# First layer's attention: two float32r halves on two row halves of the array, in place of three bfloat16 parts

## The chip, the cores and the metric

The kernel runs on all 8 cores of one Trainium2 chip, as one program that every core executes on its share of the data. No core waits for another. The metric is the device time of the slowest core in microseconds (us). The engines are named as in the profile: PE is TensorE's matmul, PEld its weight load, DVE VectorE, ACT ScalarE, POOL GpSimd, and SP the queue of SyncE that issues DMAs.

## The reference

Four layers follow each other. In each, `x = x + s * g`, where `s` is an attention over the normalised `x` and `g` the SiLU of a small feed-forward net. The change touches only the attention of the first layer:

```
qkv = input_sequence @ w_qkv                      # input (2, 1024, 128), 16 heads of 8
q, k, v = jnp.split(qkv, 3, axis=-1)
q = q * SCALE                                     # 128 ** -0.5
scores = jnp.einsum('bhqd,bhkd->bhqk', q, k)      # 1024 x 1024 for each head
weights = jax.nn.softmax(scores, axis=-1)
ctx = jnp.einsum('bhqk,bhkd->bhqd', weights, v)
return ctx.transpose(0, 2, 1, 3).reshape(bs, sl, od) @ w_out
```

Each core computes this attention in full for one of the two sequences, all 16 heads of it, so it is the same work on each core. The other layers, whose code the change leaves as it is, make up the rest of the program.

## The kernel before, in words

The program is a row of blocks, and at the end of a block all engines wait for each other. Inside one, each engine runs its own list of instructions, in the order in which it was written, and waits on semaphores. Nothing is reordered by a scheduler.

The projection block of the first layer (`layer0`, from L1490) makes q and k transposed, 128 channels by 1024 positions, and v. Then q and k are each split into three bfloat16 parts (`Split`, L199 to L203 on DVE), whose products give the accuracy of float32. SP stores the parts to DRAM (L212), the block ends when they have landed, and only in the next block SP loads a head's stack back: 8 dimensions by 3 parts by 3 parts are 72 rows, for q and for k (L1156).

In `attention_twice_phase` (L1088) a step is one tile of 128 rows of one head; there are 16 x 8 = 128 of them. A tile of queries is multiplied with all 1024 keys in two products of 512 columns (L1231), and DVE takes the negative maximum of each row (L1310). A head's eight columns of maxima are split in four small steps by POOL, turned by PE (L1240), copied by ACT (L1367) and sent by a DMA (L1170) into three extra rows of the second query stack. Two heads later, counted in steps 16 steps later, the same scores are made again the other way round, keys on the partitions, with the maximum already subtracted by those three rows (75 rows, L1250); ACT takes the exponential (L1357), 512 columns at a time, and PE multiplies with the values (L1264), four products of 256 columns on four groups of 32 columns of the array. Per head ACT copies the sums out (L1362), PE turns them in four products (L1274), DVE adds the parts (L1318), inverts (L1322) and scales (L1326).

So a step on PE is: one turned product, two score products, the other turned product, four products with the values of the tile two steps earlier. The eight PSUM banks are: two pairs for the scores, one for each turned product, one for the sums, and one that the small turning products share. Ahead of the first turned product 9 filler products (`warm_up`, L1471) are issued. After the attention, `project_out_phase` starts at L1400.

## Time and profile before

| | us |
|---|---|
| three runs | 1111.22, 1115.16, 1119.27 |
| median | 1115.16 |
| the profiled execution | 1121.99 |
| its span, first to last instruction, slowest core | 1120.2 |
| first layer's projections, to the first scores | 19.3 to 39.8 |
| scores alone, 16 steps | 39.8 to 61.7 |
| both products, 112 steps | 61.7 to 240.4 |
| turned products alone, 16 steps, and the end | 240.4 to 265.4 |
| everything after the first layer's attention | 265.4 to 1120.2 |

The profiled execution took 1.8 us more than its own span, and 6.8 us more than the median of the three runs. The stages were read off core 3, the slowest; each line is a stretch between two instructions that the timeline shows. The attention of the first layer thus takes 226 us of the span. In the rows further down, "busy" is the time in which an engine ran an instruction, and the duration of a matmul contains the time that its results take through the array, so that the distance from one start to the next says what it costs and not its duration.

### The profile page before, as it was taken

How to read it: one execution, taken by the hardware profiler on the slowest of the kernel's cores; microseconds unless marked ns; L12 is line 12 of the kernel's file. 1: busy time of each engine (PE TensorE's matmuls, PEld its weight loads, DVE VectorE, ACT ScalarE, POOL GpSimd, SP SyncE). 2: the span in 40 equal slices, each digit the busy share in tenths (PEclk: the TensorE clock that was granted, in tenths of full speed). 3: DMA queues.
4: the chain of work that ended last, by engine and by line, in shares of the span. 5: the costliest groups of instructions: out<-in, count | busy, mean ns of one | idle time of the engine just before them, and what ended most of it. 6: DMA issues, size and time to landing. Idle time of an engine off the chain costs nothing. (4 is left out here: it accounts for less than half of the span.)

```text
span 1120.2 us, 18988 instructions; the slowest of 8 cores (1092.4 to 1120.2 us)
## 1 busy us (share of the span) xinstructions
PE 894.2 (80%) x7097; PEld 499.6 (45%) x7097; DVE 680.7 (61%) x1149; ACT 582.1 (52%) x1131; POOL 158.4 (14%) x340
## 2 busy tenths in 40 slices
PE   3599999998934469989999899999649636888858
PEld 2033333334422225556555555555436525666646
DVE  3777888851016274767567665752354556999964
ACT  2067787775213244767577666756323324444422
POOL 0100100000000200010000100001000006666710
PEclk9599999999976555999799998969779967999979
DMA  2211111102862575765667656631000032111100
GB/s 58 83 47 44 49 54 48 46 22 87 194 172 76 159 201 164 214 205 183 222 177 221 200 168 190 218 101 58 1 1 1 1 93 61 45 49 45 39 2 5
DMA packets 117179, 112.09 MB, mean 100 GB/s; under 512 B 20688, under 2 KB 104704, under 8 KB 117088
## 3 DMA queue, kind: packets, MB, share of 16 engines
q1 hardware_dynamic: 115024, 110.36, 33.4%
q8 instruction: 57, 0.93, 0.4%
q10 hardware_dynamic: 2064, 0.52, 0.2%
q14 instruction: 34, 0.28, 0.1%
HBM read 64.72 MB, written 45.91 MB: 99 GB/s over the span
## 5 line engine op out<-in xcount | busy, mean ns | idle before, releaser
L1310 DVE TENSOR_REDUCE l_att_negmax<-psum 128x1 f32<-128x1024 f32 x128 | 155.8, 1224 | 44.9 <-PE psum L1231 44.8
L1357 ACT ACTIVATE l_att_probsT<-psum 128x512 f32<-128x512 f32 x256 | 148.8, 597 | 46.1 <-PE psum L1250 44.4
L992 DVE TENSOR_REDUCE l_att_negmax<-psum 128x1 f32<-128x1024 f32 x128 | 156.7, 1224 | 4.4
L1036 ACT ACTIVATE l_att_probsT<-psum 128x512 f32<-128x512 f32 x172 | 103.0, 601 | 60.4 <-PE psum L883 56.1
L990 DVE TENSOR_TENSOR psum<-psum,l_att_bias 128x256 f32<-128x256 f32 (+1 forms) x128 | 53.1, 415 | 114.7 <-PE psum L862 91.1
L1250 PE MATMUL psum<-l_att_qb,l_att_kb 75*128 75x512 bf16 x256 | 97.5, 384 | 0.3
L1231 PE MATMUL psum<-l_att_ka,l_att_qa 72*128 72x512 bf16 x256 | 83.2, 409 | 14.9 <-DMA l_att_ka<-l_k_dram 12.8
L862 PE MATMUL psum<-l_att_k_last,l_att_q 72*128 72x512 bf16 (+4 forms) x208 | 66.0, 385 | 21.4 <-DMA l_att_k_last<-l_k_last_dram 21.4
L1264 PE MATMUL psum<-l_att_probsT,l_att_v 128*32 128x256 f32 x1024 | 81.6, 391 | 0.3 <-issue 0.2
L569 ACT ACTIVATE l_att_probs<-psum,l_att_negmax 128x1024 f32<-128x1024 f32 x32 | 35.7, 1115 | 75.1 <-DVE l_att_negmax L517 74.8
L878 PE MATMUL psum<-ident,l_att_windows 128*128 128x128 f32 x352 | 73.2, 300 | 1.3 <-ACT l_att_probsT L1036 1.0
L1048 ACT ACTIVATE l_att_windows<-psum,l_att_negmax 128x256 f32<-128x256 f32 (+1 forms) x128 | 59.2, 462 | 18.7 <-DVE l_att_negmax L992 18.7
L883 PE MATMUL psum<-l_att_q,l_att_k_last 75*64 75x128 bf16 (+4 forms) x240 | 67.7, 304 | 0.0
L883 PE MATMUL psum<-l_att_q,l_att_k_first 75*64 75x128 bf16 (+4 forms) x240 | 64.9, 294 | 0.0
L907 PE MATMUL psum<-l_att_probsT,l_att_v 128*32 128x256 f32 (+1 forms) x838 | 62.4, 400 | 0.0
L369 POOL TENSOR_TENSOR l_att_spun<-l_att_unit_rows,l_spin 128x514 f32<-128x514 f32 x32 | 37.5, 1190 | 175.6 <-ACT l_att_unit_rows L575 175.6
L431 PE MATMUL psum<-w_pos_table,l_att_chosen 128*128 128x256 f32 x192 | 54.7, 394 | 6.2 <-DVE l_att_chosen L497 6.2
L1063 ACT ACTIVATE l_att_bias_rows<-psum 128x512 f32<-128x512 f32 x64 | 38.3, 598 | 38.5 <-PE psum L938 38.4
L878 PEld LDWEIGHTS psum<-ident,l_att_windows 128*128 128x128 f32 x352 | 49.7, 155 | 17.4 <-issue 5.4
L497 DVE SCALAR_TENSOR_TENSOR l_att_chosen<-l_att_rot,w_before,l_att_chosen 128x256 f32<-128x256 f32 x48 | 48.6, 1065 | 13.0 <-ACT l_att_chosen L561 13.0
L1250 PEld LDWEIGHTS psum<-l_att_qb,l_att_kb 75*128 75x128 bf16 x256 | 24.5, 96 | 61.8 <-ACT l_att_probsT L1357 37.9
L862 PE MATMUL psum<-l_att_k_first,l_att_q 72*128 72x512 bf16 (+4 forms) x160 | 44.6, 329 | 8.8 <-ACT l_att_windows L1048 8.5
(377 smaller groups left out, 1573.8 us busy)
## 6 DMA issues: line engine op xcount, KB each, us to landing
l_bias_scratch<-l_att_bias_rows SPq DMA_DIRECT2D x16, 1024.0 KB, 10.3
l_att_bias<-l_bias_scratch SPq DMA_DIRECT2D x16, 1024.0 KB, 9.1
l_band_scratch<-l_att_windows SPq DMA_DIRECT2D x32, 512.0 KB, 5.7
l_att_band<-l_band_scratch SPq DMA_DIRECT2D x16, 1024.0 KB, 5.9
l_bias_scratch<-l_fill SPq DMA_DIRECT2D x2, 1536.0 KB, 8.5
l_band_scratch<-l_fill SPq DMA_DIRECT2D x2, 1536.0 KB, 16.8
l_att_qa<-l_q_dram SPq DMA_DIRECT2D x16, 144.0 KB
l_att_ka<-l_k_dram SPq DMA_DIRECT2D x16, 144.0 KB
```

The costliest lines, as they stand in the source:

```text
L862: last = nc.tensor.matmul(score_bank[n % 2][:, half, k0 - lo:k1 - lo], q[jq][0:STACK, u * P:(u + 1) * P], k[0:STACK, k0:k1], start=True, s ...
L878: done = nc.tensor.transpose(out[:, u * P - lo:(u + 1) * P - lo], rows[:, x0:x0 + P], c.ident[:, :])
L883: done = nc.tensor.matmul(out[keys, q0 - lo:q1 - lo], k, q[jq][:, q0:q1], start=True, stop=True)
L907: last = nc.tensor.matmul(out_bank[quad * QUAD:(quad + 1) * QUAD, at:at + q1 - q0], v[head % 2][:, m, tile, :], probsT[(n - t + tile) % NP ...
L992: nc.vector.tensor_reduce(negmax[head % 2][:, u:u + 1], flat, AX.X, ALU.max, negate=True).then_inc(maxed, 1)
L1036: nc.scalar.activation(probsT[n % NP][:, half * CH:(half + 1) * CH], turned_bank[half], ACT.Exp).then_inc(probs_ready[half], 1)
L1048: nc.scalar.activation(windows[head % NW][:, u, x0:x0 + w1 - w0], score_bank[n % 2].rearrange("p a n -> p (a n)")[:, w0:w1], ACT.Identity, ...
L1231: last = nc.tensor.matmul(score_bank[s % 2][:, h, :], qa[j][0:ROWS, u * P:(u + 1) * P], ka[j][0:ROWS, h * CH:(h + 1) * CH], start=True, st ...
L1250: nc.tensor.matmul(turned_bank[h], kb[j][:, t * P:(t + 1) * P], qb[j][:, h * CH:(h + 1) * CH], start=True, stop=True).then_inc(turned_read ...
L1264: done = nc.tensor.matmul(out_bank[x * QUAD:(x + 1) * QUAD, cols], v[j][:, t, :], probsT[s % NP][:, x * FOUR:(x + 1) * FOUR], start=(t == ...
L1310: nc.vector.tensor_reduce(negmax[j][:, u:u + 1], score_bank[s % 2].rearrange("p a n -> p (a n)"), AX.X, ALU.max, negate=True).then_inc(max ...
L1357: nc.scalar.activation(probsT[s % NP][:, h * CH:(h + 1) * CH], turned_bank[h], ACT.Exp).then_inc(probs_ready[h], 1)
```

## The change

The three bfloat16 parts become two float32r halves, a high and a low one. ACT writes the high one, DVE the low one, straight from PSUM (`high_step`, `low_step`). A head's stack has 8 x 2 x 2 = 32 rows and two more: zeros for the first product, the two halves of the maximum against ones for the turned one. Both stacks lie in one tile, rows 0 to 33 and rows 64 to 97, so that the two products read different row halves of the array. The accumulation in two halves of the output bank, and with it DVE's additions per head, are gone.

The stack of the first head comes straight from the halves in SBUF, by six DMAs of the projection block on SP's and ACT's queues, and POOL fills the constant rows in that block. The stores to DRAM move into the attention block, ahead of the load of head 1. The conversion of the feed-forward weights (five DVE instructions, in `weight_steps`) moves from the projection block into the last steps of the attention.

The lag between the scores of a tile and its turned product falls from 16 steps to 13. The maxima of a head are turned in the middle of the third step after its last tile, instead of at the end of the fourth, and two and a half steps are left before they are needed instead of four. The turned products of the first 512 queries take two banks by turns and the others one bank; the small turning products use one of the first two. 12 filler products stand ahead of the first scores, and two more in each of the first 15 steps.

```diff
...
+        self.high_made = c.sem(ctx, f"{tag}_high_made")
...
+    def high_step(self, side, g, src, scale):
+        dst = self.parts[side][0][:, g * CH:(g + 1) * CH]
+        self.nc.scalar.activation(dst, src, ACT.Copy, scale=scale).then_inc(self.high_made, 1)
+
+    def low_step(self, dve, side, g, src, scale):
+        cols = slice(g * CH, (g + 1) * CH)
+        dve.wait_ge(self.high_made, side * NC + g + 1)
+        self.nc.vector.scalar_tensor_tensor(self.parts[side][1][:, cols], src, scale, self.parts[side][0][:, cols].bitcast(F32),
+                                            ALU.mult, ALU.subtract).then_inc(self.low_made, 1)
...
+    FIRST_LOADS = 6
...
+        self.q, self.k = [[c.sb(ctx, f"{tag}_{s}{j}", [2 * QUAD + PAIR_ROWS + 2, S], F32R) for j in range(2)] for s in "qk"]
...
+    def first_query_steps(self, sp, halves):
+        for nq in range(2):
+            sp.wait_ge(halves.high_made if nq == 0 else halves.low_made, NC)
+            for y in range(2):
+                rows = slice(y * 2 * DH + nq, (y + 1) * 2 * DH, 2)
+                sp.dma_start(self.q[0][rows, :].bitcast(F32), halves.parts[0][nq][0:DH, :].bitcast(F32)).then_inc(self.loaded[0], 16)
+
+    def first_key_step(self, queue, halves, nk):
+        rows = slice(nk * 2 * DH, (nk + 1) * 2 * DH)
+        twice = halves.parts[1][nk][0:DH, :].bitcast(F32).rearrange("p (y s) -> p y s", y=1).broadcast_to([DH, 2, S])
+        queue.dma_start(self.k[0][rows, :].bitcast(F32), twice).then_inc(self.loaded[0], 16)
...
+    LAG = 13
+    MAX_STEP, OUT_STEP = UT + 2, UT + LAG + 3
+    ROWS = PAIR_ROWS
+    FULL = ROWS + 2
+    TURN = 2 * QUAD
     FOUR = S // 4
+    STACK_LOADS = 3
...
-        turned_bank = [c.psum[:, 4 + h, :] for h in range(2)]
+        early_bank = [c.psum[:, 4 + j, :] for j in range(2)]
+        late_bank = c.psum[:, 7, :]
         out_bank = c.psum[:, 6, :]
-        side_bank = c.psum[:, 7, :]
+
+        def turned_bank(n, h):
+
+            return late_bank if h else early_bank[n % 2]
+
+        max_bank = early_bank[(MAX_STEP - LAG - 1) % 2]
+        side_bank = early_bank[(OUT_STEP - LAG - 1) % 2]
...
+            def load(at, q_side, k_side, head, loaded):
+                for y in range(2):
+                    first = at + y * ROWS // 2
+                    sp.dma_start(q_side[first:first + ROWS // 2, :].bitcast(F32), query_pairs(q_dram, head)).then_inc(loaded, 16)
+                sp.dma_start(k_side[at:at + ROWS, :].bitcast(F32), key_pairs(k_dram, head)).then_inc(loaded, 16)
+
+            halves.store_steps(sp, (q_dram, k_dram))
+            sp.wait_ge(halves.stored, halves.store_count())
+            for head in range(HB + 1):
+                if head < HB:
+                    if head > 0:
+                        after(sp, scores_ready, UT * (head - 1))
+                        load(0, q[head % 2], k[head % 2], head, a_loaded[head % 2])
+                if head > 0:
+                    done = head - 1
+                    after(sp, turned_ready[1], UT * (done - 1))
+                    load(TURN, q[done % 2], k[done % 2], done, b_loaded[done % 2])
+                    sp.wait_ge(max_kept, done + 1)
+                    sp.dma_start(q[done % 2][TURN + ROWS:TURN + FULL, :].bitcast(F32), max_rows[:, :].bitcast(F32)).then_inc(rows_loaded, 16)
...
+            def scores(n, h):
+                head, u = divmod(n, UT)
+                j = head % 2
+                if u == 0 and h == 0:
+                    loads = STACK_LOADS * (head // 2) + (stacks.FIRST_LOADS if j == 0 else STACK_LOADS)
+                    pe.wait_ge(a_loaded[j], 16 * loads)
+                if h == 0:
...
+            def turn_max(head):
+                pe.wait_ge(max_split, 2 * (head + 1))
+                after(pe, probs_ready[0], min(MAX_STEP + UT * head - LAG, ALL))
+                nc.tensor.matmul(max_bank[0:2 * UT, 0:P], max_parts[:, :].bitcast(F32), c.ident[:, :], start=True, stop=True)\
+                    .then_inc(max_turned, 1)
+
+            def scores_turned(n, h):
+
+                head, t = divmod(n, UT)
+                j = head % 2
+                if t == 0 and h == 0:
+                    pe.wait_ge(b_loaded[j], 16 * STACK_LOADS * (head // 2 + 1))
+                    pe.wait_ge(rows_loaded, 16 * (head + 1))
+                after(pe, probs_ready[h], n if h else n - 1)
+                if h == 0:
+                    after(pe, max_kept, min((n + LAG - 1 - MAX_STEP) // UT + 1, HB))
+                    after(pe, head_done, min((n + LAG - 1 - OUT_STEP) // UT + 1, HB))
+                nc.tensor.matmul(turned_bank(n, h), k[j][TURN:TURN + FULL, t * P:(t + 1) * P],
+                                 q[j][TURN:TURN + FULL, h * CH:(h + 1) * CH], start=True, stop=True).then_inc(turned_ready[h], 1)
+
+            def weighted(n):
+
+                head, t = divmod(n, UT)
+                if t == 0:
+                    pe.wait_ge(v_ready, head + 1)
+                    after(pe, out_kept, head)
                 for h in range(2):
-                    last = nc.tensor.matmul(score_bank[s % 2][:, h, :], qa[j][0:ROWS, u * P:(u + 1) * P],
-                                            ka[j][0:ROWS, h * CH:(h + 1) * CH], start=True, stop=True)
-                last.then_inc(scores_ready, 1)
...
+            def turn_out(head):
...
-                pe.wait_ge(max_kept, min(head + 3, HB))
...
-                    last = nc.tensor.transpose(side_bank[:, k * P:(k + 1) * P], out_parts[j][:, k * P:(k + 1) * P], c.ident[:, :])
+                after(pe, probs_ready[0], min(OUT_STEP + UT * head - LAG, ALL))
+                for x in range(2):
...
+            warm_up(c, out_bank, 12)
+            for n in range(ALL + LAG + 5):
+                if 0 <= n - LAG < ALL:
+                    scores_turned(n - LAG, 0)
+                if n < ALL:
+                    scores(n, 0)
+                head = head_at(n, MAX_STEP)
+                if head is not None:
+                    turn_max(head)
+                head = head_at(n, OUT_STEP)
+                if head is not None:
+                    turn_out(head)
+                if 0 <= n - LAG < ALL:
+                    scores_turned(n - LAG, 1)
+                if n < ALL:
+                    scores(n, 1)
+                if n < LAG + 2:
+                    warm_up(c, out_bank, 2)
+                if 0 <= n - LAG - 2 < ALL:
+                    weighted(n - LAG - 2)
...
+            parts = side_bank[:, 0:FOUR].rearrange("p (k x d) -> p x k d", k=2, x=4)
+
+            def invert(head):
                 dve.wait_ge(out_turned, head + 1)
-                after(dve, head_done, head)
-                parts = side_bank.rearrange("p (r k h x) -> p h k x r", r=2, k=2, h=4)
...
-                nc.vector.reciprocal(recip[:, :], sums[:, :, DH]).then_inc(recip_done, 1)
+                nc.vector.reciprocal(recip[:, :].rearrange("p (x k z) -> p x k z", x=4, k=2), parts[:, :, :, DH:DH + 1]).then_inc(recip_done, 1)
 
             def scale(head):
                 dve.wait_ge(recip_done, head + 1)
-                nc.vector.tensor_tensor(heads_out[:, :, bass.ds(head * DH, DH)], sums[:, :, 0:DH],
-                                        recip[:, :].rearrange("p (u z) -> p u z", z=1).broadcast_to([P, UT, DH]),
...
+                if head is not None:
+                    invert(head)
+                    scale(head)
+                if n < ALL:
+                    top(n)
+                if n == ALL:
+                    late_steps(dve)
...
+            def exps(n, h):
+                if h == 0:
+                    after(act, pv_done, n - NP + 1)
+                act.wait_ge(turned_ready[h], n + 1)
+                nc.scalar.activation(probsT[n % NP][:, h * CH:(h + 1) * CH], turned_bank(n, h), ACT.Exp).then_inc(probs_ready[h], 1)
+
+            def keep_out(head):
                 act.wait_ge(pv_done, UT * (head + 1))
                 after(act, out_turned, head - 1)
-                nc.scalar.activation(out_parts[j][:, :], out_bank, ACT.Copy).then_inc(out_kept, 1)
...
+        made = c.sem(ctx, "l0_proj_made")
+        v_kept = c.sem(ctx, "l0_v_kept")
+        scales = float(P) ** -0.5, 1.0
+        with nc.Block() as block:
+            @block.gpsimd
+            def _(pool):
+                stacks.fill_steps(pool)
+
+            @block.sync
+            def _(sp):
+                stacks.first_query_steps(sp, halves)
+                sp.wait_ge(halves.low_made, 2 * NC)
+                stacks.first_key_step(sp, halves, 1)
```

On PE, one step in full flow before, with a small product after it; `l_att_ka`, `l_att_qa` are the first pair of stacks, `l_att_kb`, `l_att_qb` the second, and L1264 multiplies with the values:

```order
L1250 MATMUL psum<-l_att_qb,l_att_kb 128x512 [waits l0_att_probs_ready0]
L1231 MATMUL psum<-l_att_ka,l_att_qa 128x512 [waits l0_att_maxed]
L1231 MATMUL psum<-l_att_ka,l_att_qa 128x512
L1250 MATMUL psum<-l_att_qb,l_att_kb 128x512 [waits l0_att_probs_ready1]
L1264 MATMUL psum<-l_att_probsT,l_att_v 32x256 [waits l0_att_probs_ready0]
L1264 MATMUL psum<-l_att_probsT,l_att_v 32x256
L1264 MATMUL psum<-l_att_probsT,l_att_v 32x256 [waits l0_att_probs_ready1]
L1264 MATMUL psum<-l_att_probsT,l_att_v 32x256
L1240 MATMUL psum<-l_att_ident,l_att_max_parts 24x128 [waits l0_att_max_split]
```

The same place after the change; L1313 is the turned product, L1291 the scores, L1299 turns the maxima:

```order
L1313 MATMUL psum<-l_att_q,l_att_k 128x512 [waits l0_att_max_kept,l0_att_probs_ready0]
L1291 MATMUL psum<-l_att_k,l_att_q 128x512 [waits l0_att_maxed]
L1299 MATMUL psum<-ident,l_att_max_parts 16x128 [waits l0_att_probs_ready0,l0_att_max_split]
L1313 MATMUL psum<-l_att_q,l_att_k 128x512 [waits l0_att_probs_ready1]
L1291 MATMUL psum<-l_att_k,l_att_q 128x512
L1325 MATMUL psum<-l_att_probsT,l_att_v 32x256 [waits l0_att_probs_ready0]
L1325 MATMUL psum<-l_att_probsT,l_att_v 32x256
L1325 MATMUL psum<-l_att_probsT,l_att_v 32x256 [waits l0_att_probs_ready1]
L1325 MATMUL psum<-l_att_probsT,l_att_v 32x256
```

The turned products and the scores now alternate, so that neighbours lie on different row halves. The small product stands between the two pairs, once in eight steps, and the turned product of the next step waits until its result was copied out.

On SP's queue, the start of the attention block before and after the change; the DMAs into `l_att_q` and `l_att_k` from DRAM are the stacks:

```order
L212 DMA l_k_dram<-l_k_parts 128x1024 [waits l0_low_made]
L1490 UNCONDITIONAL_BRANCH [waits l0_parts_stored]
L1153 UNCONDITIONAL_BRANCH [waits barrier_Pool_Activation_PE_DVE_SP_release]
L1156 DMA l_att_qa<-l_q_dram 72x1x1024
L1156 DMA l_att_ka<-l_k_dram 72x1x1024
```

```order
L1163 DMA l_att_k<-l_k_low 16x1x1024 [waits l0_low_made]
L1532 UNCONDITIONAL_BRANCH
L1240 UNCONDITIONAL_BRANCH [waits barrier_Pool_Activation_PE_DVE_SP_release]
L249 DMA l_q_dram<-l_q_high 128x1024 [waits l0_high_made]
L249 DMA l_q_dram<-l_q_low 128x1024 [waits l0_low_made]
L249 DMA l_k_dram<-l_k_high 16x8x1024 [waits l0_high_made]
L249 DMA l_k_dram<-l_k_low 16x8x1024 [waits l0_low_made]
L1245 DMA l_att_q<-l_q_dram 16x1024 [waits l0_halves_stored]
L1245 DMA l_att_q<-l_q_dram 16x1024
L1246 DMA l_att_k<-l_k_dram 32x1x1024
```

The block's end no longer waits for the stores, and what waits for them now is the stack of head 1, which is due eight steps into the attention.

## Rows read from the trace of the kernel before

**Rows 1.** Windows of core 3: stretch, length, busy time by engine, PE clock, DMA.

```profile
39.80:61.70 21.90, 19.68 (x50) 6.05 (x51) 18.83 (x16) 1.55 (x2) 1.96 (x10) 0.51 0.14 41
61.70:240.40 178.70, 178.56 (x1397) 59.37 (x1396) 143.91 (x184) 141.41 (x251) 13.46 (x65) 1.00 0.15 45
240.40:265.40 25.00, 22.65 (x193) 7.56 (x189) 4.26 (x25) 19.14 (x37) 1.04 (x5) 1.00 0.04 13
400.00:510.00 110.00, 96.10 (x710) 54.14 (x711) 68.55 (x99) 66.21 (x136) 7.99 (x34) 0.75 0.64 185
```

**Rows 2.** Timeline, one step in full flow: start, length, engine, line, work.

```profile
70.26 0.39 PE L1250 MATMUL psum<-l_att_qb,l_att_kb 75*128 75x512 bf16 x1
70.49 0.60 PE L1231 MATMUL psum<-l_att_ka,l_att_qa 72*128 72x512 bf16 x2
70.92 0.38 PE L1250 MATMUL psum<-l_att_qb,l_att_kb 75*128 75x512 bf16 x1
71.23 0.64 PE L1264 MATMUL psum<-l_att_probsT,l_att_v 128*32 128x256 f32 x8
71.81 0.39 PE L1250 MATMUL psum<-l_att_qb,l_att_kb 75*128 75x512 bf16 x1
72.29 1.19 ACT L1357 ACTIVATE l_att_probsT<-psum 128x512 f32<-128x512 f32 x2 [0.35 <-PE psum L1250]
72.67 1.22 DVE L1310 TENSOR_REDUCE l_att_negmax<-psum 128x1 f32<-128x1024 f32 x1 [0.32 <-PE psum L1231]
```

**Rows 3.** Groups of instructions by line: busy us, mean ns, idle before.

```profile
L1322 DVE RECIPROCAL l_att_recip<-l_att_sums 128x8 f32<-128x8 f32 x15 | 2.9, 195 | 0.1
L1504 PEld LDWEIGHTS psum<-xnT,w_l_qkv 128*128 128x128 f32 x8 | 2.3, 305 | 4.3 <-issue 4.3
L1231 PEld LDWEIGHTS psum<-l_att_ka,l_att_qa 72*128 72x128 bf16 x256 | 24.4, 100 | 41.0 <-DMA l_att_ka<-l_k_dram 13.0 <-DVE l_att_negmax L1310 12.9 <-issue 1.7
```

**Rows 4.** Timeline, last steps with turned products alone, and the end.

```profile
258.94 0.76 PE L1250 MATMUL psum<-l_att_qb,l_att_kb 75*128 75x512 bf16 x2
260.21 0.66 PE L1274 MATMUL psum<-ident,l_att_out_parts 128*128 128x128 f32 x4
260.70 0.60 PE L1250 MATMUL psum<-l_att_qb,l_att_kb 75*128 75x512 bf16 x2
262.99 0.60 ACT L1362 ACTIVATE l_att_out_parts<-psum 128x512 f32<-128x512 f32 x1 [0.72 <-PE psum L1264]
264.33 0.50 DVE L1318 TENSOR_REDUCE l_att_sums<-psum 128x18 f32<-128x36 f32 x4 [2.44 <-PE psum L1274]
265.10 0.22 DVE L1326 TENSOR_TENSOR mixed<-l_att_sums,l_att_recip 128x64 f32<-128x64 f32 x1
```

**Rows 5.** Timeline, projection block to the first scores and their maxima.

```profile
25.93 0.61 ACT L1521 ACTIVATE l_k_parts<-psum 128x512 bf16<-128x512 f32 x1
33.29 0.93 SPq L1156 DMA_DIRECT2D l_att_qa<-l_q_dram  x1
40.92 18.90 DVE L1310 TENSOR_REDUCE l_att_negmax<-psum 128x1 f32<-128x1024 f32 x16 [8.12 <-PE psum L1231]
57.92 2.26 PEld L1471 LDWEIGHTS psum<-ident 128*128 128x128 f32 x9 [0.28 <-issue]
61.74 0.10 PEld L1250 LDWEIGHTS psum<-l_att_qb,l_att_kb 75*128 75x128 bf16 x1
```

**Rows 6.** DMA view, 20 to 60 us: issues, KB each, median us to landing.

```profile
l_q_dram<-l_q_parts SPq DMA_DIRECT2D x3, 256.0 KB, 2.9
```

**Rows 7.** Timeline, the last head's maxima: ACT's copy and SP's DMA.

```profile
245.87 0.25 ACT L1367 ACTIVATE l_att_max_rows<-psum 24x128 bf16<-24x128 f32 x1
246.14 0.73 SPq L1170 DMA_DIRECT2D l_att_qb<-l_att_max_rows  x1
```

**Rows 8.** Windows of core 3, the half microsecond in which that DMA moved.

```profile
247.50:248.00 0.50, 0.50 (x9) 0.16 (x8) 0.00 (x0) 0.50 (x2) 0.00 (x0) 1.00 0.06 12
```

**Rows 9.** Timeline, feed-forward net: float32 products of 512 columns, two records each.

```profile
279.28 13.90 PE L1600 MATMUL psum<-l_h,l_w 128*128 128x512 f32 x32
```

336 lines of the change are left out of this document (120 added, 216 removed).

## Prediction

> **What bounds the kernel now.** I read the windows by stage first, then one step of the timeline in the longest stage, then the groups of instructions for the shapes that are dear, then the two ends of the attention. Everything behind 265.4 us is untouched code and, as no core waits for another, only moves earlier. The windows give the attention's stages [rows 1]: 21.9 us for 16 steps of scores alone, 178.7 us for 112 steps with both products, 25.0 us for the rest. In the long stage PE is busy 178.56 of 178.70 us at a granted clock of 1.00, the 2.4 GHz level, while DVE has 143.91 and ACT 141.41. PE sets the end there, at 178.7 / 112 = 1.60 us a step, small products included.
>
> The step in the timeline [rows 2] splits that: first turned product at 70.26, two score products from 70.49, second turned product at 70.92, values from 71.23 to 71.81. So a product of 512 columns costs 0.22, the change to the values' shape 0.09 more (0.31 from the last turned product to the first with the values), the values 0.57. Together 4 x 0.22 + 0.09 + 0.57 = 1.54; a head's small products add the other 0.06 a step. ACT and DVE wait 0.35 and 0.32 us for PE in each step, so they set in when PE gets faster. In the first 16 steps DVE does, with 18.90 / 16 = 1.18 us for a maximum when nothing holds it [rows 5].
>
> **The change part by part.** All times are positions in the profiled execution.
>
> *Start.* ACT's last high half is ready at about 25.8: in its place the last bfloat16 copy starts at 25.93 [rows 5], and ACT now has one copy a chunk instead of two. DVE's low half follows, about 0.7, at 26.5. SP has by then four query DMAs behind it; its first could start with the queries' high half near 23.8 and each takes 0.8 to issue (0.93 for such a row [rows 5]), so the key's DMA is issued from 27.0 to 27.8. It lands 2.9 after its start [rows 6], at 29.9. The block ends at about 27.8; 0.5 for the barrier; PE then does 12 fillers. Nine took 3.8 us, mostly at the low clock (57.92 to 61.74 [rows 5], clock 0.51 in that stage [rows 1]), 0.42 each; at the high level half of that. So the fillers end between 30.9 and 33.4, and I take 30.9, since PE has just worked at the projections. First maximum at 31.6 instead of 40.92. POOL's fills lie in the projection block beside the work named; from 19.3 they have 8.5 us and cost nothing within them.
>
> *First 13 steps.* 13 x 1.18 = 15.3, DVE's pace. PE has two score products and two fillers, 2 x 0.22 + 2 x 0.21 = 0.86, under that at the high clock; at the low one 1.7, which would add 7 over the 13 steps. The stack of head 1 now waits for the stores: SP starts them at 28.3, four at 0.93, then they have to land (2.9), then three loads at 0.8 and 2.9 again: 28.3 + 3.7 + 2.9 + 2.4 + 2.9 = 40.2, and the stack is due at 31 + 8 x 1.18 = 40.4. The stores are 512 KB instead of 256, so I take 1 us of stall, between 0 and 3. Step 13 begins at 31.6 + 15.3 + 1 = 47.9.
>
> *Steps 13 to 127, 115 of them.* The row for a float32r product doesn't exist here. The nearest are the bfloat16 product of 512 columns, 0.22 [rows 2], and the float32 one, 13.90 / 32 for a record and two records a product, 0.87 [rows 9]. I take 0.22: two halves in four combinations stand for one float32 number, so each holds about half of its digits, as a bfloat16 part holds a third, and it is the product of whole float32 numbers that needs the 0.87. That is an inference from the code and no measurement, so 0.87 keeps a chance below. Then, do the two row halves run side by side? The row for that is the values' product: four products of 256 columns on four column groups, eight records, go through in 0.57 [rows 2], where in single file they would take 4 x 0.87 / 2 = 1.74. Groups of the array do work at once here. If a pair costs 0.22, PE needs 2 x 0.22 + 0.09 + 0.57 = 1.10, and per head a small product, two transposes (0.66 for four [rows 4]) and the broken pairs, about 0.9, or 0.11 a step: 1.21. DVE needs 1.18 and per head an inversion and a scaling, 0.20 and 0.22 [rows 3, 4]: 1.23. ACT needs 2 x 0.54 and per head about 0.6: 1.16. Three engines within 0.07 of each other, coupled through single banks, don't run at the slowest one's pace. The nearest row for that coupling is the stage of turned products alone, where scores cost nothing: it began at 240.4 [rows 1], its sixteenth pair at 260.70, so 20.3 us for 15 steps, 1.35, and a step between two heads' small products took 1.27 (258.94 to 260.21 [rows 4]). With DVE added and the wait for the scaling ahead of a bank's reuse (one step in eight, up to 0.45), but two transposes fewer a head, I take 1.31, from 1.23 (DVE alone) to 1.60 (PE as now). 115 x 1.31 = 150.7; step 128 begins at 198.6.
>
> The new wait on the maxima fits: from ACT's copy at 245.87 to the DMA's movement before 248.00 [rows 7, 8] are 2.1 us, with 0.4 to 0.9 for PE and ACT ahead of it 3.0, and two and a half steps are 3.3.
>
> The page "TensorEngine Tiling (Array Packing)" of the Trainium skill, section "Tiling Modes", says that changing the mode, and not only the tile, drains the engine. The 0.09 in the row agrees. By it each small product between the pairs costs two changes more, an estimate of 0.2 a head and kind, 16 x 2 x 0.2 = 6 us; the 0.9 a head above holds most of it.
>
> *Last 13 steps and the end.* 13 x 1.26 = 16.4, to 215.0. The end took 265.32 - 260.70 - 1.26 = 3.4; the copy of the sums is half as wide (0.60 now [rows 4]), two transposes and the four additions (0.50 [rows 4]) are gone: 2.4. End at 217.4. The weights' conversions, 2.9 us of DVE, stand where DVE has only two instructions a head; were they not hidden, 2.9 would come back.
>
> *Sum.* 265.3 - 217.4 = 47.9 saved: 9.3 at the start, 4.5 by the shorter first stage (16.3 against 20.8 from the first maximum on), 28.0 in the long one (150.7 against 178.7, with 3 steps more), 6.2 at the end (18.8 against 25.0). The profiled execution would be 1121.99 - 47.9 = 1074.1. It stands 6.8 over the median of the runs, so the forecast is 1067.
>
> **The rivals.**
>
> 1. *The row halves don't overlap*, or the weight loads show. Then PE stays at 1.60 and the gain is 47.9 - 115 x 0.29 = 14.5: 1100. For it: each product brings its own weights, a float32 load of 128 columns took 0.305 against 0.100 in bfloat16 [rows 3], and four of the long ones in a step would be 1.2. Against it: loads run beside products in every row here. 0.15.
>
> 2. *Several passes, slower than before.* If float32r goes as float32, a pair costs 0.87 even when overlapped: 2 x 0.87 + 0.66 + 0.11 = 2.51 a step, 115 x 1.20 = 138 more than forecast. The first 13 steps, with 2 x 0.87 + 0.42 on PE, take 1.0 more each, the last 13 1.1 more: 27. Together 1067 + 165 = 1232. The loss begins where a step costs 1.31 + 47.9 / 115 = 1.73, that is a pair over 0.48. For it: the only 4-byte product in the trace runs so. 0.07.
>
> 3. *The clock falls.* PE would have gaps now. In the next layer, with PE busy 96 of 110 us, the granted clock is 0.75 [rows 1], half of the time at 1.2 GHz. At that level a step is 2.2, so the mean pace is 1.64 and the time 1067 + 38 = 1105. Against it: the stage of turned products alone kept 1.00 with PE busy 22.65 of 25.00 us [rows 1], which is about what I expect of the new stage. 0.05.
>
> 4. *The engines hold each other up more than in the stage of turned products alone*, a pace of 1.45: 1067 + 115 x 0.14 = 1083. It is the upper part of the main case and has its chance within it.
>
> The page "TensorE: Matmul & The Clock Gate" of the Trainium skill, Part 3, gives 3.07 times for four row tiles of 32 rows, hence an estimate of 1.5 to 2 for two halves; a pair would be 0.22 to 0.29, PE at most at 1.35 a step, and the time by that at most 1072. No row here shows row groups at work together.
>
> **How the numbers follow.** The main case (pairs overlap, one pass, high clock) has 0.73 and its own range is 1055 (1.23 a step, start as forecast, 3 for the runs' spread) to 1086 (1.45, and 3 at the start). The first rival, 1090 to 1106, has 0.15, the second 0.07, the third 0.05. The range that holds 8 in 10 takes the main case and most of the first rival: 1053 to 1102. Over 1% faster is under 1104 (1% is about what a measurement of this kernel can tell from no change): 0.73, 0.12 of the first rival and 0.02 of the third make 0.87. Within 1%: 0.03 and 0.02 of the same two, 0.05. Slower: the second and 0.01 of the third, 0.08.
>
> **What would show it.** First maximum near 31.6, and PE's clock at 1.00 behind it. In the long stage: starts of L1313 and L1291 in a pair a few hundredths apart (overlap) or 0.22 apart (rival 1) or 0.87 (rival 2); DVE busy over 90% of the stage, steps of 1.31, the releaser of PE's waits DVE's maxima and ACT's exponentials. One small product per eight steps with a step up to 0.45 longer behind the sums. No wait on DMA but for the stack of head 1. The last step near 215 and the untouched rest, from the out projection on, at 854.8 us as before. The prediction is wrong if the pair costs more than 0.3, if the clock isn't 1.00, or if a bank's wait pushes all three engines above 1.45.

## The result

The changed kernel takes 1228.55 us (median of 4 runs, 1215.89 to 1229.91), the kernel before 1116.53 (4 runs, 1111.22 to 1119.27). The ratio is 1.0999, with a 95% interval of 1.0924 to 1.1073. It is 10% slower, where 4% faster was forecast. Some executions of any kernel here take some per cent longer, with the cores of one die at a lower clock than the others; all ratios leave them out.

The windows of core 3, the slowest, answer to [rows 1]; columns as there.

```profile
31.00:36.00 5.00, 5.00 (x23) 3.18 (x24) 4.03 (x4) 0.00 (x0) 0.00 (x0) 0.98 0.78 272
36.00:60.00 24.00, 24.00 (x66) 14.62 (x66) 12.55 (x11) 2.64 (x4) 0.57 (x3) 0.50 0.16 45
100.00:200.00 100.00, 96.78 (x512) 31.42 (x504) 52.03 (x51) 47.04 (x91) 2.85 (x15) 0.50 0.09 28
338.00:373.00 35.00, 33.72 (x164) 11.05 (x160) 4.28 (x10) 16.25 (x31) 0.57 (x3) 0.50 0.00 1
```

The PE clock, the third number from the end, is what stands out. Before, it stood at 1.00 through the long stage. Now it falls at 36 us, in the fifth step of scores, to 0.50, the 1.2 GHz level, and stays there to the end of the attention. PE was busy by the records when it fell: 5.00 of 5.00 us in the first window and 24.00 of 24.00 in the second. The other cores fell at 35 (core 7), 41 to 43 (1, 2 and 5), 64 (0 and 4) and 101 us. Core 6 was the last:

```profile
36.00:60.00 24.00, 24.00 (x158) 12.75 (x156) 21.29 (x19) 10.83 (x20) 1.15 (x6) 1.00 0.20 59
60.00:95.00 35.00, 32.51 (x286) 12.85 (x278) 28.60 (x29) 26.11 (x52) 1.72 (x9) 1.00 0.13 39
120.00:200.00 80.00, 77.40 (x408) 24.96 (x408) 41.61 (x41) 37.73 (x73) 2.48 (x13) 0.50 0.10 28
```

The view of the cores (span, mean clock) shows that the time goes with the clock:

```profile
core 3: 1228.1 us, clock 0.744
core 6: 1171.9 us, clock 0.796
```

One step of core 3 at the low clock, in the timeline, answers to [rows 2]:

```profile
120.25 0.79 PE L1313 MATMUL psum<-l_att_q,l_att_k 34*128 34x512 f32 x1
120.26 0.79 PE L1291 MATMUL psum<-l_att_k,l_att_q 34*128 34x512 f32 x1
120.85 0.62 PE L1313 MATMUL psum<-l_att_q,l_att_k 34*128 34x512 f32 x1
120.85 0.62 PE L1291 MATMUL psum<-l_att_k,l_att_q 34*128 34x512 f32 x1
121.55 1.23 DVE L1364 TENSOR_REDUCE l_att_negmax<-psum 128x1 f32<-128x1024 f32 x1 [0.94 <-PE psum L1291]
122.12 1.08 PE L1325 MATMUL psum<-l_att_probsT,l_att_v 128*32 128x256 f32 x8 [0.64 <-issue]
```

The two products of a pair start within 0.01 us of each other, so the row halves do run side by side. This step takes 2.16 us (119.39 to 121.55 between two maxima), and DVE waits 0.94 for PE in it. With the steps that carry a head's small products the mean is higher: the maxima of core 3 from 100 to 200 us are busy for 49.86 us, which at 1.225 each is 40.7 of them, 2.46 us a step. The groups of the profile's page sum the waits up: DVE idles 128.1 us ahead of its maxima, ACT 169.5 ahead of its exponentials.

```profile
L1364 DVE TENSOR_REDUCE l_att_negmax<-psum 128x1 f32<-128x1024 f32 x128 | 156.8, 1225 | 128.1 <-PE psum L1291 127.9
L1396 ACT ACTIVATE l_att_probsT<-psum 128x512 f32<-128x512 f32 x256 | 144.2, 597 | 169.5 <-PE psum L1313 169.5
```

The ends of the attention on core 3, beside [rows 5] and [rows 4]: first maximum at 31.75, last scaling at 374.72.

```profile
31.75 1.23 DVE L1364 TENSOR_REDUCE l_att_negmax<-psum 128x1 f32<-128x1024 f32 x1 [6.28 <-PE psum L1291]
374.72 0.23 DVE L1375 TENSOR_TENSOR mixed<-psum,l_att_recip 128x64 f32<-128x64 f32 x1
```

The rest of the span, 1228.1 - 375.0 = 853.1, is the 854.8 of before. All of the loss lies between 31.75 and 375 us.

### The profile page after: what moved, and what is told of

It is laid out like the page before. It is cut to its first block and busy times, and to the rows that moved or that the text cites. A ratio compares the mean times of both kernels' runs of the same rounds, so it can differ in the third digit from the quotient of the medians.

```text
span 1228.1 us, 19134 instructions; the slowest of 8 cores (1171.9 to 1228.1 us)
## 1 busy us (share of the span) xinstructions
PE 1016.9 (83%) x7147; PEld 549.1 (45%) x7147; DVE 673.6 (55%) x1083; ACT 568.6 (46%) x1127; POOL 154.4 (13%) x310
## 5 line engine op out<-in xcount | busy, mean ns | idle before, releaser
L1364 DVE TENSOR_REDUCE l_att_negmax<-psum 128x1 f32<-128x1024 f32 x128 | 156.8, 1225 | 128.1 <-PE psum L1291 127.9
L1396 ACT ACTIVATE l_att_probsT<-psum 128x512 f32<-128x512 f32 x256 | 144.2, 597 | 169.5 <-PE psum L1313 169.5
L1313 PE MATMUL psum<-l_att_q,l_att_k 34*128 34x512 f32 x256 | 167.0, 728 | 0.0
L1291 PE MATMUL psum<-l_att_k,l_att_q 34*128 34x512 f32 x256 | 164.0, 717 | 0.5 <-DMA l_att_k<-l_k_low 0.5
L1042 DVE TENSOR_REDUCE l_att_negmax<-psum 128x1 f32<-128x1024 f32 x128 | 156.8, 1225 | 4.4
L1325 PE MATMUL psum<-l_att_probsT,l_att_v 128*32 128x256 f32 x1024 | 137.8, 633 | 9.6 <-issue 9.6
L1086 ACT ACTIVATE l_att_probsT<-psum 128x512 f32<-128x512 f32 x172 | 103.3, 603 | 58.1 <-PE psum L933 53.8
L1313 PEld LDWEIGHTS psum<-l_att_q,l_att_k 34*128 34x128 f32 x256 | 66.1, 304 | 113.1 <-issue 60.4
L1291 PEld LDWEIGHTS psum<-l_att_k,l_att_q 34*128 34x128 f32 x256 | 64.7, 298 | 3.5 <-issue 2.4
L1325 PEld LDWEIGHTS psum<-l_att_probsT,l_att_v 128*32 128x32 f32 x1024 | 26.4, 139 | 86.7 <-issue 79.9
```

Source lines behind the costliest of these rows:

```text
L1042: nc.vector.tensor_reduce(negmax[head % 2][:, u:u + 1], flat, AX.X, ALU.max, negate=True).then_inc(maxed, 1)
L1086: nc.scalar.activation(probsT[n % NP][:, half * CH:(half + 1) * CH], turned_bank[half], ACT.Exp).then_inc(probs_ready[half], 1)
L1291: done = nc.tensor.matmul(score_bank[n % 2][:, h, :], q[j][0:FULL, u * P:(u + 1) * P], k[j][0:FULL, h * CH:(h + 1) * CH], start=True, stop ...
L1313: nc.tensor.matmul(turned_bank(n, h), k[j][TURN:TURN + FULL, t * P:(t + 1) * P], q[j][TURN:TURN + FULL, h * CH:(h + 1) * CH], start=True, ...
L1325: done = nc.tensor.matmul(out_bank[x * QUAD:(x + 1) * QUAD, 0:FOUR], v[head % 2][:, t, :], probsT[n % NP][:, x * FOUR:(x + 1) * FOUR], sta ...
L1364: nc.vector.tensor_reduce(negmax[head % 2][:, u:u + 1], score_bank[n % 2].rearrange("p a n -> p (a n)"), AX.X, ALU.max, negate=True).then_ ...
```

## The experiments

All are the changed kernel with an edit; most were run once, and the timed ones are named below. Three theories at the start: PE has too little to do once its products run side by side (A); the kind float32r lets the clock fall (B); 34 of 128 rows do (C).

### First set: kind, rows, side by side

`x1_bf16`: the halves, stacks and maxima rows in bfloat16. This kernel's halves carry fewer digits than float32r ones.

```diff
...
-        self.q, self.k = [[c.sb(ctx, f"{tag}_{s}{j}", [2 * QUAD + PAIR_ROWS + 2, S], F32R) for j in range(2)] for s in "qk"]
+        self.q, self.k = [[c.sb(ctx, f"{tag}_{s}{j}", [2 * QUAD + PAIR_ROWS + 2, S], BF16) for j in range(2)] for s in "qk"]
...
```

> The changed kernel with its halves in bfloat16 instead of float32r, in the same rows, banks and order (the halves then carry fewer digits, so the scores are less exact). Theory A, side by side: two products of 34 rows at once leave too little of the time with products in it for the clock to be held, whatever the kind; then as the change, clock 0.50 in the long stage, steps of 2.4 us, about 1225. Theory B, the kind: float32r products don't hold the clock as bfloat16 ones do; then clock 1.00, steps of 1.3, about 1070. Theory C, rows: products of 34 rows out of 128 don't hold it; then as A.

`x2_serial`: the turned stacks in tiles of their own, on the same row half.

```diff
...
-    TURN = 2 * QUAD
+    TURN = 0
...
+        qt, kt = stacks.qt, stacks.kt
...
```

> The changed kernel with the turned stacks in tiles of their own on rows 0 to 33, so that all four float32r products of a step use the same row half and run one after the other. Theory A (side by side leaves too little time with products): clock 1.00, steps of 1.6 as before the change, about 1100. Theories B (kind) and C (rows): clock 0.50, and a step is 4 x 0.43 + 1.0 + waits, about 2.9, so 1229 + 115 x 0.6 = about 1300.

`x3_rows64`: each product reads all 64 rows of its half; the 30 more hold zeros.

```diff
...
-                done = nc.tensor.matmul(score_bank[n % 2][:, h, :], q[j][0:FULL, u * P:(u + 1) * P],
-                                        k[j][0:FULL, h * CH:(h + 1) * CH], start=True, stop=True)
+                done = nc.tensor.matmul(score_bank[n % 2][:, h, :], q[j][0:2 * QUAD, u * P:(u + 1) * P],
+                                        k[j][0:2 * QUAD, h * CH:(h + 1) * CH], start=True, stop=True)
...
-                nc.tensor.matmul(turned_bank(n, h), k[j][TURN:TURN + FULL, t * P:(t + 1) * P],
-                                 q[j][TURN:TURN + FULL, h * CH:(h + 1) * CH], start=True, stop=True).then_inc(turned_ready[h], 1)
+                nc.tensor.matmul(turned_bank(n, h), k[j][TURN:P, t * P:(t + 1) * P],
+                                 q[j][TURN:P, h * CH:(h + 1) * CH], start=True, stop=True).then_inc(turned_ready[h], 1)
...
```

> The changed kernel with each product over all 64 rows of its row half, the 30 rows behind the stack being zero. The work of PE in time is the same. Theory C (rows), if a zero row counts: clock 1.00 and about 1070. Theories A and B: as the change, clock 0.50, 1229.

`x4_dense`: one more product of bfloat16, 128 rows, 128 columns, 512 values, in each step that has a turned product.

```diff
...
+                if h == 0:
+                    thin = c.xnT[:, :].bitcast(BF16)
+                    for _ in range(1):
+                        nc.tensor.matmul(turned_bank(n, 0), thin[:, 1:2 * P:2], thin[:, 1:2 * CH:2], start=True, stop=True)
...
```

> The changed kernel with one more bfloat16 product per step, 128 rows by 128 by 512 columns of real data into the bank of the turned product that follows (0.22 us of PE at the high clock), written over afterwards. Theory A: more time with products, 1.1 us of 1.3 instead of 0.9, so the clock may hold: steps of 1.3 to 1.4, about 1080. Theories B and C: a full product of the kind that held the clock before may do it too. If none of it holds the clock: steps of 2.4 + 0.43 = 2.8, about 1280.

Measured, beside 1110.74 for the kernel before: 1086.44, 1306.19, 1103.22, and 1288.41 as the median of three (1286.60 to 1292.52). Windows of PE alone (busy, clock). Core 3 in bfloat16:

```profile
36.00:60.00 24.00, 23.21 (x175) 1.00 0.09 25
100.00:200.00 100.00, 93.59 (x891) 1.00 0.09 25
```

Core 3 with the float32r products in single file:

```profile
36.00:60.00 24.00, 24.00 (x74) 0.61 0.17 45
100.00:200.00 100.00, 100.00 (x388) 0.50 0.07 21
```

Core 0 with 64 rows:

```profile
60.00:100.00 40.00, 37.49 (x330) 1.00 0.17 50
100.00:200.00 100.00, 93.64 (x812) 1.00 0.16 46
```

Theory A is out: in single file PE has no gap at all, and the clock is 0.50. What remains is kind and rows together: 34 rows of bfloat16 hold 1.00 on all cores, and so do 64 rows of float32r on six cores (the other two, 2 and 3, stood at 0.81). At 64 rows the clock came out as theory C expected, but not the time, 1103 instead of about 1070: float32r has a slower step at 1.00 too, as is shown further down.

The dense product of `x4_dense` stands only in steps with a turned product, from step 13 on. Five cores had fallen before theirs began. Core 2 fell at 42 us and issued its first dense product at 54.88:

```profile
36.00:41.00 5.00, 5.00 (x24) 1.00 0.26 75
44.00:60.00 16.00, 16.00 (x47) 0.50 0.11 33
```

These five stayed at 0.50 to the end of the attention, so one dense product a step did not bring the clock back. The three cores that were still at 1.00 at step 13 (0, 1 and 7, whose first dense product stands between 47 and 50 us) kept it to 241 us at least, where no core of the change itself kept it past 101. Even so the product is no remedy: its 127 steps took 222.2 us on core 0, at 1.00 throughout, against 192.3 for the kernel with 48 rows below. In its two other runs none and two of the cores have spans under 1150 us (three have here), so how many hold the clock changes from run to run.

### Second set: by how much, and is it a state

`x5_bf16_serial`: `x1_bf16` and `x2_serial` together. `x6_bf16_nofill`: `x1_bf16` without the two fillers (`warm_up`, products of 128x128 float32) in each of the first 15 steps. `x7_burst`: the change with 48 of the dense bfloat16 products ahead of three turned products. `x8_rows48`: float32r with 48 rows in each half.

```diff
...
-                if n < LAG + 2:
-                    warm_up(c, out_bank, 2)
...
+                if h == 0 and n in (27, 59, 91):
+                    for _ in range(48):
+                        nc.tensor.matmul(turned_bank(n, 0), thin[:, 1:2 * P:2], thin[:, 1:2 * CH:2], start=True, stop=True)
...
-                done = nc.tensor.matmul(score_bank[n % 2][:, h, :], q[j][0:FULL, u * P:(u + 1) * P],
-                                        k[j][0:FULL, h * CH:(h + 1) * CH], start=True, stop=True)
+                done = nc.tensor.matmul(score_bank[n % 2][:, h, :], q[j][0:48, u * P:(u + 1) * P],
+                                        k[j][0:48, h * CH:(h + 1) * CH], start=True, stop=True)
...
```

> The bf16 halves of the first experiment, but with the turned stack in tiles of its own on the same row half as the other, so that its 34-row products run one after another. Two questions. Pace at the high clock: with the halves side by side one step took 1.24 to 1.37 us (127 steps in 173.5 us). Serial, a step holds four products 0.22 apart (0.87) and the values' 0.57, 1.44 us, so the maxima should span about 183 to 190 us and the run take about 1097 to 1105. If the row halves bought nothing, it takes 1086 again. Clock: theory K (the float32r kind in itself is what the clock falls with) expects clock 1.00 throughout. Theory R (what counts is rows in use per unit of time, and 34 rows of bf16 side by side are just enough) expects 0.50 in much of the stage and about 1250.

> The bf16 halves without the two dense products in each of the first 15 steps. If these products are what keeps the clock up while PE has only scores to do, the granted clock falls to 0.50 after the first maximum (31 us), and either comes back once values join (1110 or so) or stays (1200 and more). If they are not needed, the clock stays at 1.00 and the time is 1086 or a microsecond or two less.

> The change itself with 48 dense bf16 products (128 rows, 128 columns, 512 values each) put ahead of one turned product in steps 27, 59 and 91, some 10 us at the high clock and 21 at the low. It asks whether the low clock is a state that the chip has only fallen into (theory H) or what it grants to this mix of work (theory M). Both expect the clock to rise in or behind each burst. H expects it to stay at 1.00 behind a burst for the rest of the stage, with time about 1150. M expects it to fall back to 0.50 within some tens of microseconds behind each, with about 1220 to 1260.

> The change with 48 rows in each row half instead of 34 (the added 14 hold zeros) and float32r kept. With 34 rows the clock stood at 0.50, with 64 at 1.00 on six cores. If the rows in use decide by degrees, some cores hold 1.00 and some fall, or all fall later than with 34 (36 to 95 us), with about 1110 to 1200. If the kind were all and 64 rows only just over a sharp edge, all are at 0.50 and the time is 1220 to 1240.

Measured, beside 1116.23: 1249.89, 1189.59, 1228.13, and for `x8_rows48` 1123.30 and 1123.58.

In single file the bfloat16 products lose the clock too, on every core, between 60 and 150 us. So float32r is not needed for the fall. Core 1, which fell last:

```profile
60.00:100.00 40.00, 38.74 (x297) 1.00 0.08 21
150.00:200.00 50.00, 50.00 (x211) 0.50 0.04 11
```

It also gives the worth of the row halves at the high clock. On core 1 the 16 steps from the 25th maximum to the 41st took 27.0 us (65.74 to 92.74), 1.69 a step. With the same products side by side, on core 3 of `x1_bf16`, they took 22.6 us (61.39 to 84.03), 1.41 a step.

Without the fillers of the opening, PE was busy 2.53 of 5.00 us from 31 to 36, and the clock fell right behind, on all cores, and stayed low up to 300 us, though from step 15 on this is the very mix of work that held 1.00 in `x1_bf16`. Core 3:

```profile
31.00:36.00 5.00, 2.53 (x10) 0.97 0.30 82
100.00:200.00 100.00, 96.18 (x564) 0.50 0.06 16
```

So with 34 rows of bfloat16 this mix kept the clock that it found in each of these two runs. With float32r it does not keep the high one. In `x7_burst` each burst brought 1.00 on the core, and it fell again some tens of us later. Core 0 around the second burst (its first brought 1.00 from 100 us on):

```profile
130.00:140.00 10.00, 9.16 (x80) 1.00 0.08 23
150.00:160.00 10.00, 10.00 (x56) 0.50 0.20 53
170.00:180.00 10.00, 10.00 (x59) 1.00 0.00 0
220.00:230.00 10.00, 10.00 (x60) 0.50 0.19 56
```

With 48 rows the clock was 1.00 on all eight cores from 36 to 220 us in the profiled run. Fourteen added rows of zeros keep the clock up. The time of these two runs, 1123, is still over the 1116.23 of the kernel before; ten more runs follow below.

### Third set: what it is worth, timed

`x9_bf16_rows48`: bfloat16 and 48 rows. `x10_bf16_timed` and `x11_rows48_timed`: `x1_bf16` and `x8_rows48` again. `x12_lag16`: `x9_bf16_rows48` with `LAG = 16`. They had 4, 5, 10 and 4 runs.

> bf16 halves and 48 rows in each row half (14 of zeros). Both theories of the clock that are left (rows in use per time; or rows and kind) expect 1.00 through the whole stage on every core, since either of the two steps away from the change did that alone. Pace: if the float32r kind costs the 0.15 to 0.17 us a step by which 48 and 64 rows of float32r are behind bf16 (1.51 to 1.54 against 1.37), the maxima span 173 to 175 us here, and the run takes 1083 to 1090, a ratio of 0.97 to 0.98. If instead more rows cost the pace, they span 190 us or more and the run takes about 1100.

> The first experiment's kernel (bf16 halves, 34 rows) once more, timed. One run of it took 1086 with the clock at 1.00 on all cores, while the same 34 rows serial, or without the early dense products, fell to 0.50. If it stands well clear of the edge, all runs are at 1083 to 1090. If it stands near the edge, some runs have cores at 0.50 and take 1150 to 1200.

> float32r with 48 rows, timed: its one look was disturbed by a lower clock on one die behind the attention. The clock in the attention should be 1.00 on every core in every run. By its undisturbed cores (spans 1070 to 1104) the fast runs should take 1092 to 1105, a ratio of 0.98 to 0.99: this is what the change's own form is worth once the clock holds. If rows were not the cause and the one look was luck, some runs are at 1200.

> bf16, 48 rows, with the turned pass 16 steps behind the maxima instead of 13. The prediction priced the shorter lag at three turned-only steps of about 1.26 us at the end, 3.8 us less. So this kernel should take 3 to 5 us more than the one with 13. If the end of the attention is hidden behind the next stage's loads, it takes the same.

| kernel | median us | ratio to before, 95% |
|---|---|---|
| before | 1120.5 | |
| bfloat16, 48 rows | 1095.72 | 0.976 (0.968 to 0.984) |
| bfloat16, 34 rows | 1095.41 | none: 2 of 5 runs at 1183 and 1196 |
| float32r, 48 rows | 1109.06 (1102.72 to 1135.03) | 0.992 (0.988 to 0.996) |
| bfloat16, 48 rows, lag 16 | 1095.73 | 0.981 (0.975 to 0.988) |

With 34 rows of bfloat16 two runs had a pair of cores at a mean clock of 0.744 to 0.766 (cores 2 and 3 in one, 0 and 1 in the other) and spans of 1177 to 1194: it stands at the edge. These two runs left no trace, so when the cores fell is not known. With 48 rows no run did. Rows cost no pace: 173.6 us for 127 steps with 48 rows, 173.5 with 34. Two forecasts were missed here: 1083 to 1090 for bfloat16 with 48 rows and 1092 to 1105 for float32r with 48 rows, each about 5 us under what came. The longer lag has a ratio 0.005 higher, within the intervals, so the forecast of 3 to 5 us more is neither shown nor refuted; in its profiled run the steps behind the last maximum had the clock at 0.50 on seven cores and took 36 us on core 0, instead of 21 with the lag of 13.

### Fourth and fifth set: kind or pace, and the dense products

`x13_bf16_48_nofill`: `x9_bf16_rows48` without the fillers of the first 15 steps (its forecast and those of the timed runs call them dense products). `x14_bf16_slow`: `x1_bf16` with a small fill on DVE ahead of each maximum. `x15_tail`: `x9_bf16_rows48` with one such filler in each step behind the last maximum. `x16_bf16_slower`: `x1_bf16` with one more maximum over 192 columns a step. `x17_nofill_timed` and `x18_fill_timed`: `x13_bf16_48_nofill` and `x9_bf16_rows48` on one chip.

```diff
...
+                nc.vector.memset(slack[:, n % 2, :], 0.0)
...
+                if n == ALL:
+                    pe.wait_ge(maxed, ALL)
+                if n >= ALL:
+                    warm_up(c, score_bank[0][:, 0, :], 1)
...
+                nc.vector.tensor_reduce(slack[:, n % 2:n % 2 + 1], score_bank[n % 2][:, 0, 0:192], AX.X, ALU.max)
...
```

> bf16 halves, 48 rows, without the dense products of the first 15 steps. With 34 rows leaving them out let the clock fall at 33 us on every core, and it stayed at 0.50 to the end of the stage (1190). If in the first steps PE simply has too little to do, whatever its rows, it falls here too; with 48 rows it may come back once the turned pass and the values run, with about 1100 to 1120, or stay, with 1190. If 48 rows are enough for the first steps as well, it is 1090 as with the products.

> bf16 halves, 34 rows, dense products kept, and one more VectorE operation (a 128x64 fill of a tile that nobody reads) ahead of each maximum, so that a step takes about 1.5 us, as with float32r, instead of 1.37. If the pace is what float32r lets the clock fall by, it falls to 0.50 on most cores within the first 100 us, and the time is 1190 to 1230. If the kind does it by itself, the clock stays at 1.00 on most cores and the time is 1100 to 1110.

> bf16 halves, 48 rows, and one dense product (float32, 128x128x128) in each step behind the last maximum. With bf16 and 48 rows the steps behind the last maximum took 21 us on most cores and 26 on the one whose clock fell in them, and with the longer lag 36 at 0.50. If the products hold the clock there, all cores take 21 to 24 us and the time is the same as without them or up to 3 us less (1088 to 1092). If they only delay the turned products, it takes 3 to 5 us more.

> bf16 halves, 34 rows, dense products kept, and one more maximum of VectorE in each step, over 192 columns of the same scores into a tile that nobody reads: 0.2 us by the 1.22 us for 1024 columns, so that 127 steps take 190 to 200 us at the high clock instead of 173.5, as float32r's did. If the pace is what float32r lets the clock fall by, it falls to 0.50 on most cores within the first 100 us, and the time is 1190 to 1230. If the kind does it by itself, the clock stays at 1.00 on most cores and the time is 1100 to 1115.

> bf16 halves, 48 rows, no dense products in the first 15 steps, timed. In one look the clock fell to 0.50 at 36 us and was back at 1.00 by 60 to 70 us, 127 steps took 174.9 us against 173.5 with the products, and the run 1076.5. If the products cost nothing and gain little, the ratio to the kernel before is the 0.97 to 0.98 of the kernel with them; if the look was typical, 0.96 to 0.965.

> bf16 halves, 48 rows, with the dense products, once more on the same chip as the kernel without them: 1085 to 1096, 0.970 to 0.980 of the kernel before. The products stand in PE's gaps of the first steps, so the difference between the two should be what the clock brings there, 1 to 2 us for this one, and not the 14 us by which one look had it slower.

`x14_bf16_slow` (1085.54) told nothing: the maximum behind the fill shrank from 1225 to 1161 ns, and the pace stayed. `x16_bf16_slower` did tell: 1195.63, the clock at 0.50 on all eight cores from 44 us on. Core 3:

```profile
31.00:36.00 5.00, 4.85 (x25) 1.00 0.31 89
36.00:60.00 24.00, 23.55 (x94) 0.59 0.06 15
100.00:200.00 100.00, 96.18 (x561) 0.50 0.07 17
```

A slower step alone, in bfloat16 and with the same rows and products, does what float32r did. One limit of this run: it fell in the opening, whose steps are slowed as well, and then stayed low, so it shows that pace is enough, not that float32r adds nothing of its own.

Without the fillers but with 48 rows the clock fell too, on all eight cores at 35 to 40 us, and came back by itself at 54 to 64, when the turned products and those with the values had joined. The one difference of its products from those of `x6_bf16_nofill`, where the clock stayed low, is the 14 rows of zeros. The first run of `x13_bf16_48_nofill` took 1076.53 beside 1118.07, under the 1100 to 1120 that were forecast for a clock that comes back. Core 0:

```profile
36.00:60.00 24.00, 20.45 (x95) 0.64 0.08 22
60.00:100.00 40.00, 36.56 (x349) 1.00 0.11 28
```

The kernel before does the same: its clock was 0.51 in the scores alone and 1.00 behind them [rows 1]. The fall cost little: 174.9 to 177.5 us for 127 steps against 173.5. Timed, it takes 1083.51 (0.971, 0.966 to 0.977), with the fillers 1085.81 (0.970, 0.961 to 0.979), before 1115.12. With 48 rows the fillers of the opening neither help nor hurt by anything that can be told. `x15_tail` held the clock at 1.00 on all cores behind the last maximum, but those steps took 26.2 us on core 0 instead of 21.3, and the ratio is 0.970 (0.964 to 0.976): nothing that can be told from the others.

The best versions are 2.4 to 3% faster than before: bfloat16 halves with 48 rows, at the price of digits. The change in its own number format gives 0.8% with 48 rows, an interval clear of no change, but on one chip, and the two first runs with 48 rows were no faster than the kernel before beside them.

## Why the prediction was wrong

By its steps, the working being in the prediction:

- *Start, first maximum at 31.6.* It came at 31.75. Right.
- *One pass and overlap (rivals 1 and 2).* The pair's products start together, and at a clock of 1.00 a step of 1.55 us leaves no room for two pairs of 0.87, so float32r goes in one pass. Right; the row halves are worth 0.28 us a step at the high clock, by the two bfloat16 kernels. Rival 2's sum, 1232, lies beside the 1228.55 by coincidence: nothing of its mechanism happened.
- *First 13 steps at 1.18 and 1 us of stall, 16.3 us.* On core 0 of the change, still at 1.00, they took 17.5 us (31.73 to 49.19), 1.34 a step; in bfloat16 15.6. Too low by 1.2. On core 3, with the clock down, they took 27.6.
- *Pace of 1.31 in the long stage.* This term failed on its own. Core 6, before its clock fell, the maxima of DVE alone:

```profile
58.10:95.00 36.90, 28.92 (x25) 1.00 0.14 44
```

The 28.92 us are 23.6 maxima of 1.225, so a step took 1.56 (the count, 25, takes in those that the window cuts), and a head of eight steps, from one scaling to the next (77.48 to 89.84), took 12.36, or 1.545 a step. That is over the 1.45 of rival 4. With 48 rows of float32r, at 1.00, the 114 steps behind the first 13 took 174.8 us on core 0, 1.53 a step, and with bfloat16 158.0, 1.39. So most of the miss is the kind, and the rest was there with bfloat16 too. One turned product in float32r, and the load of its weights, beside the same in the bfloat16 kernel:

```profile
80.10 0.18 PEld L1313 LDWEIGHTS psum<-l_att_q,l_att_k 34*128 34x128 f32 x1 [0.21 <-issue]
80.10 0.49 PE L1313 MATMUL psum<-l_att_q,l_att_k 34*128 34x512 f32 x1
```

```profile
132.56 0.09 PEld L1316 LDWEIGHTS psum<-l_att_q,l_att_k 34*128 34x128 bf16 x1 [0.41 <-ACT l_att_probsT L1399]
132.57 0.39 PE L1316 MATMUL psum<-l_att_q,l_att_k 34*128 34x512 bf16 x1
```

The float32r product's record is 0.10 us longer, 0.49 against 0.39, and its weights load in 0.18 instead of 0.09 us. Two pairs a step stand in the loop from PE to ACT and back, so 0.2 us could be lost by it, and 0.15 were. That the kind costs this pace is shown by the kernels that differ in nothing else; that the weight load is how it costs it fits the records, and no run separates the two. It is the second half of rival 1, "or the weight loads show", which had 0.15 and a step of 1.60. The prediction had the row for it [rows 3], 0.305 for float32 weights against 0.100, and set it aside with "loads run beside products in every row here". The size of that row would have misled as well: at the high clock the float32r load took 0.18.

The page "TensorE: Matmul & The Clock Gate" of the Trainium skill, section "Weight-path perf modes", says that the fast load of weights is for types other than float32; the records, 0.18 against 0.09, agree and put float32r on the float32 side.

- *The granted clock.* The main case took 1.00 throughout, because the stage of turned products alone kept it with PE busy 22.65 of 25.00 us [rows 1]. This is the step that decided the sign. Rival 3 named the mechanism, but at 0.05 and priced at half of the time at 1.2 GHz. It was all of the time on core 3, and a step at 1.2 GHz took 2.46 us there, not 2.2. The argument for it, gaps in PE, was the wrong one for this kernel, which had none by the records when it fell; gaps went with a fall too, in the bfloat16 kernel without fillers. The row taken as the nearest had 75 rows of the array in each product; the new kernel has 34. The record of a product is 0.39 us with 34 rows of bfloat16 as with 75 [rows 2], so busy time does not tell them apart, and the prediction read nothing else. What the runs show in its place: with 34 rows of float32r the clock fell on all eight cores, with 48 on none from the first maximum to the last, in two profiled runs; with 34 rows of bfloat16 it held at 1.39 us a step in the profiled runs and fell at a slower step. So the clock went by rows and pace together.

The page "TensorE: Matmul & The Clock Gate" of the Trainium skill, Part 1, says that the gate goes by how busy PE is. By that rule, with PE's records at 24.00 of 24.00 us, the clock would have stayed at 1.00 and the time near 1100; the measurement decides: the windows and the kernels with more rows show that busy time in the records is not that measure.

- *Last 13 steps and the end, 18.8 us,* or 20.1 from the start of the last maximum, one step earlier. From there at the high clock it took 21.3 (bfloat16, 48 rows) and 23.3 (float32r, 48 rows, core 0); where the clock fell, 25 to 36.
- *Untouched rest.* 853.1 against 854.8. Right.

Sized on core 3: the attention ended at 375.0 instead of 217.4, 157.6 later. The 48-row kernel of the same kind, at 1.00, needs 248.8 - 33.2 = 215.6 us from its first maximum to its last scaling on core 0; 185.8 were forecast and 343.2 measured. So about 30 us are pace and the two ends (1.2 in the first 13 steps, 25.7 in the long stage, 3.0 at the end), and about 128 the clock. By that, an estimate, the change with its clock held would have come out near 1228.6 - 127.6 = 1101. The 48-row kernel, whose first maximum comes 2 to 3 us later on the mean of the cores, has 0.992 of the kernel before, which is 1107 by the 1116.53 of this comparison.

What stays open: whether float32r has a share in the fall beyond its slower step, and why the cores fall at different times (35 to 101 us) with the same program. Whether fewer added rows than 14 would do is open too.

## What to carry to other kernels

When a change uses fewer rows of the array, don't take the clock from a row of the trace with more rows, however busy PE is in both: check the granted clock first, and if it fell, pad the rows that products read with zeros before adding dense products. Price a change of type in a loop of waits: here float32r cost 0.15 us a step against bfloat16, where products start behind waits and a weight load takes 0.18 instead of 0.09 us. And a mix that merely keeps its clock is not safe: time it several times and look at every core. A product added to hold the clock has to stand before the place where the clock falls: in `x4_dense` it came 8 us and more too late on five cores.

## What the runs showed of the hardware that was not expected

- The clock fell with PE busy 5.00 of 5.00 us before the fall and 24.00 of 24.00 behind it. 34 rows in each half lose it or stand at the edge, 48 hold it, and the 14 added rows are zeros.
- The same steady mix (bfloat16, 34 rows) stays at 1.00 or at 0.50, whichever it begins with: 1086 against 1190 us. With 48 rows it came back from 0.50 by itself after 17 to 24 us.
- With 64 rows of float32r two cores of eight, 2 and 3, ran at 0.81 from 32 us to 186, the others at 1.00. They stood at 0.81 at 25 us already, ahead of the first scores:

```profile
36.00:60.00 24.00, 24.00 (x116) 0.81 0.17 50
```

- A fill of 128x64 ahead of a maximum over 1024 columns cost no pace (127 steps in 173.7 us against 173.5), since the maximum's record shrank from 1225 to 1161 ns.
